# Graph attention with residual and norm: two key blocks of the mix split by GpSimd and multiplied in fp32r, and the norm's last step done by ScalarE

**Profile.** One profiled execution on the slowest core, in us unless ns is written; L12 is line 12 of the kernel. 1 busy time (PEld: TensorE's weight loads), 2 busy tenths in 40 slices (PEclk: granted clock), 3 DMA queues, 4 the chain that ended last, 5 costly groups with the idle time before them and its releaser, 6 DMA issues.

```text
span 269.5 us, 5572 instructions
## 1 busy us (share of the span) xinstructions
PE 256.2 (95%) x1548; PEld 208.5 (77%) x1548; DVE 234.0 (87%) x606; ACT 212.5 (79%) x384; POOL 213.4 (79%) x288
## 2 busy tenths in 40 slices
PE   6979899999999999999999999999999999999990
PEld 6857687887878878887878778788878788788780
DVE  0789979898899979899899979899899969998465
ACT  3388889888897979888798979989698978887610
POOL 1358964987588989899979999999989998996473
PEclk9997999999999999999999999999999999999998
DMA  5999743264447753859437743949428447010113
GB/s 139 334 362 350 245 156 106 107 228 164 157 137 242 229 177 90 264 179 251 158 92 233 241 162 128 272 156 266 162 67 252 170 164 245 4 43 0 39 38 83
DMA packets 34423, 46.41 MB, mean 172 GB/s; under 512 B 1632, under 2 KB 26208, under 8 KB 34400
## 3 DMA queue, kind: packets, MB, share of 16 engines
q1 hardware_dynamic: 34400, 46.14, 53.4%
HBM read 41.95 MB, written 4.19 MB: 171 GB/s over the span
## 4 chain that ended last, share of the span: by engine, by line
PE 86%; DVE 7%; ACT 2%; issue 2%; DMA 1%; SPq 0%; DVEq 0%
PE turned L555 19%; PE S L531 18%; PE mix L582 14%; PE S L539 8%; PE mix L590 6%; PE mix L588 6%; PE mix L589 6%; DVE masked L832 3%; PE aux L621 2%; PE aux L503 2%; DVE leaky L809 1%; PE S L582 1%; DMA x_turn<-in_x_dram 1%; DVE probsT_lo L893 1%; ACT probs L731 1%
## 5 line engine op out<-in xcount | busy, mean ns | idle before, releaser
L363 POOL TENSOR_SCALAR adj_sb<-adj_sb 128x1024 f32<-128x1024 int32 x64 | 77.8, 1215 | 17.9 <-DMA adj_sb<-in_adj_dram 12.9
L555 PE MATMUL turned<-ident,probs 128*128 128x128 f32 x512 | 77.6, 275 | 3.0 <-DVE probsT_lo L893 1.5
L555 PEld LDWEIGHTS turned<-ident,probs 128*128 128x128 f32 x512 | 61.9, 142 | 20.8 <-issue 7.4
L731 ACT ACTIVATE probs<-masked,negmax 128x1024 f32<-128x1024 f32 x64 | 74.5, 1163 | 3.4 <-DVE negmax L832 3.0
L723 ACT COPY leaky<-S 128x1024 f32<-128x1024 f32 (+3 forms) x64 | 41.5, 648 | 25.1 <-PE S L539 15.8
L809 DVE SCALAR_TENSOR_TENSOR leaky<-S,leaky 128x1024 f32<-128x1024 f32 (+3 forms) x64 | 46.9, 733 | 9.4 <-ACT leaky L723 9.4
L893 DVE TENSOR_TENSOR probsT_lo<-turned,probsT_hi 128x512 fp32r<-128x512 f32 x64 | 43.9, 686 | 12.1 <-ACT probsT_hi L741 11.4
L832 DVE CUSTOM_DVE_ANT_0 masked<-leaky,adj_sb,oldmin 128x896 f32<-128x896 f32 (+6 forms) x56 | 52.7, 941 | 1.3
L741 ACT CAST probsT_hi<-turned 128x512 fp32r<-128x512 f32 x64 | 38.6, 604 | 10.0 <-PE turned L555 9.6
L582 PE MATMUL mix<-probsT,x_sb 128*128 128x512 f32 x90 | 43.6, 593 | 0.0
L821 DVE CUSTOM_DVE_ANT_0 masked<-S,adj_sb 128x128 f32<-128x128 f32 (+6 forms) x56 | 38.0, 679 | 0.0
(11 more groups left out here) (80 smaller groups left out, 427.7 us busy)
## 6 DMA issues: line engine op xcount, KB each, us to landing
adj_sb<-in_adj_dram SPq DMA_DIRECT2D x32, 1024.0 KB, 4.9
x_sb<-in_x_dram SPq DMA_DIRECT2D x8, 512.0 KB, 6.6
out_dram<-normed SPq DMA_DIRECT2D x15, 256.0 KB, 5.5
x_turn<-in_x_dram SPq DMA_DIRECT2D x7, 512.0 KB, 3.5
x_turn<-in_x_dram SPq DMA_DIRECT2D x2, 256.0 KB, 3.1
out_dram<-normed SPq DMA_DIRECT2D x2, 128.0 KB, 2.2
a_sb<-in_L_gnn_a_dram SPq DMA_DIRECT2D x4, 0.5 KB, 7.2
```

Source lines behind the costliest of these rows:

```text
L363: nc.gpsimd.tensor_scalar(mask[:, t % RA], adj_sb[:, t % RA], -1.0, BIG, ALU.add, ALU.mult) \
L555: mm = nc.tensor.transpose(turned[:, half, k * P:(k + 1) * P], probs[:, t % 2, j * P:(j + 1) * P], ident[:])
L731: nc.scalar.activation(probs[:, t % 2], masked[:, t % 2], ACT.Exp, bias=negmax[:, c:c + 1], scale=-1.0, accum_out=rowsum[:, c:c + 1]).then ...
```

**Starting point.**

| quantity | value |
|---|---|
| device time, median of 3 | 270.9 us (269.56 to 271.47) |
| profiled execution: its time, its span | 271.32 us, 269.5 us |
| PE busy | 256.2 us, 95% |
| PE weight load busy | 208.5 us, 77% |
| DVE busy | 234.0 us, 87% |
| ACT busy | 212.5 us, 79% |
| POOL busy | 213.4 us, 79% |
| chain that ended last | PE 86%, DVE 7%, ACT 2%, issue 2% |
| granted PE clock, mean | 0.99 of full speed |

**Computes.**

```python
def _gnn(hidden, adj, a_0, a_1, a_2, a_3):            # hidden (8, 1024, 128) float32
    h = hidden
    def _edge_scores(h, a_k):
        e = jnp.einsum('bid,bjd->bij', h * a_k[:, 0], h)
        return jax.nn.leaky_relu(e, negative_slope=0.2)
    scores = jnp.where(adj == 1, _edge_scores(h, a_0), -9e15)
    scores = jnp.where(adj == 2, _edge_scores(h, a_1), scores)
    scores = jnp.where(adj == 3, _edge_scores(h, a_2), scores)
    scores = jnp.where(adj == 4, _edge_scores(h, a_3), scores)
    alpha = jax.nn.softmax(scores, axis=-1)
    return jnp.einsum('bij,bjd->bid', alpha, h)

x = _layernorm(x + _gnn(x, adj, a_0, a_1, a_2, a_3))   # (x - mean) / sqrt(var + 1e-5)
```

**Change tried.**

`LATE` goes from 3 to 2. Key blocks 2 and 3 of the mix are now both split by GpSimd (`split_late` for k = 0 in one step and k = 1 in the next) and both come last in `MIX_ORDER`, as three fp32r products each. `split_x` takes 6 blocks of `x` where it took 5. `norm` leaves GpSimd: GpSimd multiplies `negmean` by `rstd` into `shift`, and ScalarE writes `normed` as `y * rstd + shift`, at the end of the step after. The last group, `mix_pair`, still multiplies blocks 2 and 3 in fp32.

```diff
     LAST_G = NG - 1
     PAIR = 2 * P
-    LATE = G - 1
-    MIX_ORDER = (0, 1, 4, 5, 2, 6, 7, LATE)
+    LATE = G // 2
+    MIX_ORDER = (0, 1, 4, 5, 6, 7, 2, 3)
     OLD = TB - 1
     RA = 8
...
         probsT = sb("probsT", [P, 2, G, HALF])
         probsT_hi = sb("probsT_hi", [P, 2, G, HALF], F32R)
         probsT_lo = sb("probsT_lo", [P, 2, G, HALF], F32R)
-        late_hi = sb("late_hi", [P, HALF], F32R)
-        late_lo = sb("late_lo", [P, HALF], F32R)
+        late_hi = sb("late_hi", [P, G - LATE, HALF], F32R)
+        late_lo = sb("late_lo", [P, G - LATE, HALF], F32R)
         x_hi = sb("x_hi", [P, 2, TB - LATE, D], F32R)
         x_lo = sb("x_lo", [P, 2, TB - LATE, D], F32R)
         h_hi = sb("h_hi", [P, 2, N], F32R)
...
         moments = sb("moments", [P, 2, G, 2])
         rstd = sb("rstd", [P, 2, G])
         negmean = sb("negmean", [P, 2, G])
+        shift = sb("shift", [P, 2, G])
         lifted = sb("lifted", [P, TB])
         lowered = sb("lowered", [P, TB])
         uneven = sb("uneven", [P, TB])
...
         stats_ready = sem("stats_ready")
         moments_ready = sem("moments_ready")
         norm_step = sem("norm_step")
+        shift_ready = sem("shift_ready")
         normed_ready = sem("normed_ready")
         odd_step = sem("odd_step")
         odd_ready = sem("odd_ready")
...
         verdict_ready = sem("verdict_ready")
         dve_turn = sem("dve_turn")
+        act_turn = sem("act_turn")
         pool_turn = sem("pool_turn")
         sp_turn = sem("sp_turn")
...
                 nc.gpsimd.tensor_tensor(u_lo[:, n % 2, cols], u_sb[:], u_hi[:, n % 2, cols].bitcast(F32),
                                         ALU.subtract).then_inc(u_lo_ready, 1)
-            def split_late(r, g):
-                whole = probsT[:, g % 2, LATE]
+            def split_late(r, g, k):
+                whole, nth = probsT[:, g % 2, LATE + k], (G - LATE) * g + k + 1
                 pool.wait_ge(probsT_ready, due(r, PERIOD, G * (g + 1)))
                 if g >= 1:
                     pool.wait_ge(mix_step, due(r, PERIOD, G * g))
                 own_turn(pool, r, pool_turn)
-                nc.gpsimd.tensor_scalar(late_hi[:], whole, 1.0, 0.0, ALU.mult, ALU.add).then_inc(late_hi_ready, 1)
-                pool.wait_ge(late_hi_ready, due(r, GROUPS, g + 1))
-                nc.gpsimd.tensor_tensor(late_lo[:], whole, late_hi[:].bitcast(F32), ALU.subtract) \
+                nc.gpsimd.tensor_scalar(late_hi[:, k], whole, 1.0, 0.0, ALU.mult, ALU.add).then_inc(late_hi_ready, 1)
+                pool.wait_ge(late_hi_ready, due(r, (G - LATE) * GROUPS, nth))
+                nc.gpsimd.tensor_tensor(late_lo[:, k], whole, late_hi[:, k].bitcast(F32), ALU.subtract) \
                     .then_inc(late_lo_ready, 1)
             def split_x(r, n):
...
                 pool.wait_ge(moments_ready, due(r, PERIOD, G * g + k.stop))
                 if g >= 1:
-                    pool.wait_ge(normed_ready, due(r, GROUPS, g if g < LAST_G - 1 else g - 1))
+                    pool.wait_ge(normed_ready, due(r, GROUPS, min(g, LAST_G - 1)))
                 own_turn(pool, r, pool_turn)
                 nc.gpsimd.tensor_scalar(negmean[:, b, k], moments[:, b, k, 0], -1.0, 0.0, ALU.mult, ALU.add) \
                     .then_inc(norm_step, 1)
...
                 pool.wait_ge(odd_step, due(r, 6 * BATCHES, 6 * n + 5))
                 nc.gpsimd.tensor_tensor(odd[:], odd[:], uneven[:], ALU.add).then_inc(odd_step, 1)
-            def norm(r, g):
+            def find_shift(r, g):
                 b = g % 2
                 find_rstd(r, g, g, slice(0, G))
                 pool.wait_ge(norm_step, due(r, 3 * GROUPS, 3 * g + 3))
-                pool.wait_ge(stored[b], due(r, 8 * GROUPS, 16 * (g // 2) + 16))
                 own_turn(pool, r, pool_turn)
-                for k in range(G):
-                    ins = nc.gpsimd.tensor_scalar(normed[:, b, k], y[:, b, k], negmean[:, b, k:k + 1],
-                                                  rstd[:, b, k:k + 1], ALU.add, ALU.mult)
-                ins.then_inc(normed_ready, 1)
+                nc.gpsimd.tensor_tensor(shift[:, b], negmean[:, b], rstd[:, b], ALU.mult).then_inc(shift_ready, 1)
             make_mask(0, 0)
             make_mask(0, 1)
...
                 if s < T and s % TB == 4:
                     split_x(r, s // TB)
                 g, at = divmod(s - MIX, G)
-                if at == 0 and 0 <= g < LAST_G:
-                    split_late(r, g)
+                if at < G - LATE and 0 <= g < LAST_G:
+                    split_late(r, g, at)
                 if (s - NORM) % G == 0 and s >= NORM and (s - NORM) // G < LAST_G - 1:
-                    norm(r, (s - NORM) // G)
+                    find_shift(r, (s - NORM) // G)
                 if s % TB == CHECK and TB <= s - CHECK <= T:
                     check_batch(r, s // TB - 1)
...
                 if j == G:
                     pe.wait_ge(probsT_lo_ready, due(r, PERIOD, G * (g + 1)))
                     pe.wait_ge(x_lo_ready, due(r, BATCHES, g // 2 + 1))
-                if j == LATE:
-                    pe.wait_ge(late_lo_ready, due(r, GROUPS, g + 1))
-                    mm = mix_parts(mix[:], g // 2 % 2, j, late_hi[:], late_lo[:], last=True)
+                if LATE <= j < G:
+                    k = j - LATE
+                    pe.wait_ge(late_lo_ready, due(r, (G - LATE) * GROUPS, (G - LATE) * g + k + 1))
+                    mm = mix_parts(mix[:], g // 2 % 2, j, late_hi[:, k], late_lo[:, k], last=(j == G - 1))
                 else:
                     mm = mix_into(mix[:], g, j, slice(0, HALF))
                 if i % 2:
...
                     act.wait_ge(back_ready, due(r, GROUPS, g))
                 nc.scalar.copy(mixT[:], mix[:]).then_inc(mixT_ready, 1)
+            def norm(r, g):
+                b = g % 2
+                act.wait_ge(shift_ready, due(r, GROUPS, g + 1))
+                act.wait_ge(stored[b], due(r, 8 * GROUPS, 16 * (g // 2) + 16))
+                own_turn(act, r, act_turn)
+                for k in range(G):
+                    ins = nc.scalar.activation(normed[:, b, k], y[:, b, k], ACT.Identity,
+                                               bias=shift[:, b, k:k + 1], scale=rstd[:, b, k:k + 1])
+                ins.then_inc(normed_ready, 1)
             def copy_pair(pair):
                 act.wait_ge(last_mixed, pair + 1)
...
                     copy_mix(r, g)
                 if 0 <= s - TURN < T:
                     copy_turned(r, s - TURN, 1)
+                g, at = divmod(s - NORM - 1, G)
+                if at == 0 and 0 <= g < LAST_G - 1:
+                    norm(r, g)
             steps(act, step)
             copy_pair(0)
```

**Predicted.** The prediction took TensorE as the limit before and expected GpSimd's list to set the pace of a batch after: 270.9 + 7.4 - 3 - 0.5 + 0.7 = 275.5 us, between 270.6 and 279.5.

**Outcome.** Run time went up by 4.1%.

The kernel after takes 281.99 us (median of 4 runs, 280.96 to 282.91) against 271.19 us before: the ratio is 1.041, with an interval of 1.037 to 1.044. It is 10.8 us slower. The forecast of 275.5 us had the direction and less than half of the size, and the time lies above its range.

What follows compares the result with a forecast made beforehand.

Steps and rivals of the forecast that it cites:

- TensorE's saving: In the mix, a block as three fp32r products instead of plain fp32 saves 0.17 us per group, 2.5 us in all.
- GpSimd sets the pace of a batch: GpSimd's second split stands ahead of u_lo, for which TensorE's next scores wait: 1.5 us more for each of four batches.
- 7.4 us for GpSimd: GpSimd's longer list: 1.5 us for each of four batches and about 1.4 us at the first where it binds.
- 3 for faster masks: GpSimd's masks run somewhat faster as VectorE waits more, giving back perhaps 3 us.
- 0.5 for TensorE outside the stretch: TensorE's saving shows only before and after the stretch where GpSimd sets the pace: 0.5 us.
- 1.5 less the masks' relief: Per batch, GpSimd's 2.2 us of added work minus 0.7 of slack is 1.5 us, before faster masks give time back.
- a smaller first one: The first batch where GpSimd binds loses about 1.4 us, beside 1.5 us for each of four others.
- its other way: GpSimd's lead and faster masks absorb its work, ScalarE hides its norms, TensorE's 2.5 us show less the tail: 269.2 us.
- The tail term: At the end, the copy of the first pair stands behind ScalarE's last norm, which waits for GpSimd's shift: about 0.7 us more.

**Why the prediction had the direction and missed the size.**

**The main cause.** The change moved 2.6 us off TensorE and put work on two engines that had little slack at the place where it went: a second split on GpSimd and four norm instructions on ScalarE. With both added pieces cut down to 32 columns the kernel took 268.2 us, 2.6 us faster than before. With the split alone back at full size it took 276.9 us, with the norm alone back 274.9 us, with both 282.0 us. So the split is worth 7 to 9 us of the loss and the norm 5 to 7.

**TensorE's saving, 0.17 us in each of 15 groups, 2.5 us: borne out, though not measured by itself.** A plain fp32 block took 0.86 us of the chain before, an fp32r block three times 0.23. The kernel with both loads cut down was 2.6 us faster than before. That is the sum of all that it has left of the change, with the norm gone from GpSimd's list and a memset at the start, which has 0.88 us of the chain. The prediction also said that the saving would hardly show in the kernel as changed, and it did not.

**GpSimd sets the pace of a batch through the low part of u (u_lo): right in kind, low in size.** The prediction said that TensorE already waited for this part before the change, since it ended at 188.76 us and the scores started at 189.01. The rows do not say that. TensorE's product before the scores is this one, and no idle time stands between the two:

```profile
188.65 0.60 PE L555 MATMUL turned<-ident,probs 128*128 128x128 f32 x4
```

So the part was ready 0.25 us ahead of its use, and the change used that lead up. With only the split part of the change TensorE stood idle for 2.83 us until u_lo was done, and its scores started 0.19 us after it. The prediction took 7.4 us for GpSimd, took off 3 for faster masks and 0.5 for TensorE outside the stretch, 3.9 us net. The whole change with ScalarE's norm cut down, where GpSimd waited for no other engine, was 5.8 us slower than before. Per batch, its list took 31.86 us against 30.67 before, 1.2 us more. The prediction had 1.5 less the masks' relief. That relief was near what was guessed: a mask took 1187 ns in place of 1250, 0.5 us for eight of them. The 5.8 us are about five batches of 1.2 us, where the prediction counted four and a smaller first one.

**VectorE, slowed by the second split: no term of the prediction.** VectorE's busy time grew from 234.0 to 240.5 us with no instruction added. With the second split cut down it was 232.7 us, with both loads cut down 233.6, and with the norm alone cut down 236.5. One row of before and two of after show what grows: the same instruction of VectorE takes twice as long where GpSimd's split runs beside it.

```profile
113.61 0.88 DVE L832 CUSTOM_DVE_ANT_0 masked<-leaky,adj_sb,oldmin 128x640 f32<-128x640 f32 x1
...
115.79 1.28 POOL L387 TENSOR_TENSOR late_lo<-probsT,late_hi 128x512 fp32r<-128x512 f32 x1
115.98 1.77 DVE L845 CUSTOM_DVE_ANT_0 masked<-leaky,adj_sb,oldmin 128x640 f32<-128x640 f32 x1
```

The eight instructions of this shape took 1002 ns in the mean before and 1524 after. So part of the split's 7 to 9 us may reach TensorE through VectorE and not through the length of GpSimd's list. The runs cut the split as a whole and do not part the two ways.

**ScalarE counted for 0.7 us, in the tail alone: wrong, and the step that failed.** The prediction weighed the four norm instructions only where they stand ahead of the copy of the last group's first pair. In the steady part it gave them no term and no reason, and said only of its other way that ScalarE hides its norms in its idle time. The tail term was near: from the start of the last exp to the end took 19.1 us before, 20.2 after, and 19.0 with the norm cut down, 1.1 us. These rows of the kernel after show it, with the copy behind the norm, the norm behind GpSimd's shift, and TensorE idle for 0.95 us:

```profile
267.58 0.21 POOL L439 TENSOR_TENSOR shift<-negmean,rstd 128x4 f32<-128x4 f32 x1
267.82 1.65 ACT L757 ACTIVATE normed<-y,shift,rstd 128x128 f32<-128x128 f32 x4 [3.21 <-POOL shift L439]
269.38 0.35 ACT L765 COPY masked<-S 128x256 f32<-128x256 f32 x1
...
269.78 0.44 PE L607 MATMUL S<-ident,masked 128*128 128x128 f32 x2 [0.95 <-ACT masked L765]
```

But the norm as a whole cost 5.1 us in the changed kernel (282.0 against 276.9 with it cut down). Its four instructions run for 1.65 us in a row, once for each group of four tiles, at the end of a step. The next step begins with the copy of the scores, and that step also holds the copy of `mix`, for which the next group's first product waits, and the copy of `probsT`, for which GpSimd's split waits. Before the change ScalarE was busy for 85% of the time between 80 and 240 us (136.6 of 160), and idle in gaps of at most 1.2 us. The norms went ahead of the copies of the scores for 384 and for 896 columns. These rows of before (80 to 240 us: busy us, mean ns, idle before) have the gaps there:

```profile
L723 ACT COPY leaky<-S 128x896 f32<-128x896 f32 x5 | 4.5, 909 | 3.2 <-PE S L539 3.2
...
L723 ACT COPY leaky<-S 128x384 f32<-128x384 f32 x5 | 2.4, 480 | 2.4 <-PE S L539 2.4
```

That is 0.64 and 0.48 us each time, where 1.65 us had to go. After the change both gaps are 0.0. With the norm part alone the copy of `mix` started 1.78 us after the start of the group's last product, where it had been 0.93, and the chain lost about 0.3 us for each group there. That kernel took 275.4 us, 4.2 more than before, though GpSimd's wait for `probsT` had grown from 3.6 to 21.9 us.

**How the two go together.** After the change GpSimd still waited for ScalarE's `probsT`, 4.2 us in five waits, 0.84 us for each. Its own list takes 31.86 us for a batch, and the batch took 32.41. The traces read as if a batch went through both lists: from ScalarE, late by its norms, into GpSimd's splits and masks, to u_lo, and from there to TensorE. This was read from the waits and not isolated. The two prices, each taken with the other load cut down, add up to 15.3 us, where both together cost 13.8. That gap of 1.5 us is no larger than what the spread of the four times allows, so it does not show the loop either.

**The sum of the miss.** GpSimd's part was 1.9 us short (5.8 against 3.9 net) and ScalarE's 4.4 us (5.1 against 0.7). With the 0.3 us by which the kernel before came out slower than the 270.9 of the sum, that is about the 6.5 us between 275.5 and 282.0. The other way that the prediction named, everything hidden, adds up to 269.1 us and not to the 269.2 that it gave.

**Moving the norm off GpSimd did help GpSimd.** With the norm left there and the split added, the kernel took 295.0 us, 13 us more than the whole change. Moving the norm to ScalarE is a good trade once the second split is there, and a loss of 4.2 us without it.

**In-order lists.** In the trace of the kernel with the norm part alone, around 150 us, ScalarE's instructions start in the order of the program: the four norms at 149.60, the copy of the scores at 151.15, the exp at 151.71, the copy of `mix` at 153.80. The Trainium skill, page "TensorE: Matmul & The Clock Gate", section "Architectural detail: the array is 16× 32×32, not 1× 128×128", says that ScalarE's queue is strictly first in, first out. By that rule, work added at the end of a step delays all that follows it, needed or not, and this trace agrees: the copy of `mix` came 0.85 us later with a norm ahead of it.

**To carry to other kernels.**

An engine's busy share says nothing of where its idle time lies: before work goes to an engine at 85%, look at what stands next in its list, who waits for that, and whether the gap there is as long as the new work. When four engines run at 85 to 100% in a software pipeline, price the added instructions on every engine that gets some, as if they were on the path, and let a saving on the busiest engine count only after that. Look also at how long the other engines' instructions take beside the new work. Two kernels that each cut one added load down to a few columns, and one that cuts both, give the shares of a loss directly.

**What the hardware showed.**

- The same GpSimd mask (128x1024, int32 to fp32) takes 1055 ns in the median but up to 2103 ns before and 2002 after. The long ones are those that run beside one instruction of VectorE, the one that makes `masked` from `leaky` and `adj_sb`. In the kernel before, 23 masks had none of these beside them and took 1064 ns at most. The 41 others took 1307 ns in the mean. After the change it was 25 masks of at most 1063 ns, and 39 of 1259 in the mean. The Trainium skill, page "GPSIMD Engine Reference", section "8. Key points", says that GpSimd shares its SBUF interfaces with VectorE and that VectorE instructions with two SBUF inputs contend with it. The traces agree, as that instruction reads two tensors in SBUF, though no run here took VectorE's work away.
- ScalarE's norm on 128x128 takes 492 ns, and four in a row 1.65 us, hardly less than GpSimd's four at 1.76 us. One on 128x32 took 420 ns in the median. So most of the price is per instruction: a quarter of the columns saved some 70 ns.
- With the split alone, TensorE's idle 2.83 us at a new batch were followed by some 3 us at the 1.2 GHz level (granted clock 0.50, 172 to 175 us). The three passes of scores then took 2.72 us from start to start of what followed (171.83 to 174.55), where before the change they took 1.48 (158.56 to 160.04), so 1.24 us more.
